# Filler products on TensorE in a 1,024-step recurrence, with a burst ahead of its loop

**Profiler page.** The page is one execution under the profiler, slowest core; times in us unless marked ns, Lnnn a source line. Parts: engine busy times, 40 slices in busy tenths (PEclk is TensorE's granted clock), DMA queues, the critical chain, the costliest instruction groups (busy, mean ns, idle before and its releaser), DMA issues. The chain is left out here.

```text
span 4285.2 us, 106668 instructions
## 1 busy us (share of the span) xinstructions
PE 3439.2 (80%) x42622; PEld 1931.6 (45%) x42622; DVE 2433.5 (57%) x3696; ACT 1711.6 (40%) x3362; POOL 521.8 (12%) x475
## 2 busy tenths in 40 slices
PE   0489999999999999999984655599999986555554
PEld 0244454444544445444431345466666652222222
DVE  7256766666676666766535743388888854211211
ACT  0234444444444444444423300055555544333332
POOL 0001111111111111111112100022222210000000
PEclk9689999999999999999997656699999998555555
DMA  6544444445444444443405100000000000000000
GB/s 124 106 126 112 115 119 113 122 110 126 117 107 126 106 122 116 119 124 99 109 15 117 43 4 5 9 11 10 15 10 10 15 6 0 0 20 20 0 20 20
DMA packets 119704, 285.61 MB, mean 67 GB/s; under 512 B 42795, under 2 KB 51123, under 8 KB 115219
## 3 DMA queue, kind: packets, MB, share of 16 engines
q1 hardware_dynamic: 115923, 269.07, 25.1%
q0 software_dynamic: 3392, 10.89, 1.1%
HBM read 49.02 MB, written 25.37 MB: 17 GB/s over the span
## 5 line engine op out<-in xcount | busy, mean ns | idle before, releaser
L481 PE MATMUL ps<-conv_hi,cw_glu_hi 128*128 128x512 f16 x2048 | 778.1, 380 | 2.2 <-DVE conv_lo L717 2.2
L482 PE MATMUL ps<-conv_lo,cw_glu_hi 128*128 128x512 f16 x2048 | 776.2, 379 | 0.0
L483 PE MATMUL ps<-conv_hi,cw_glu_lo 128*128 128x512 f16 x2048 | 776.2, 379 | 0.0
L1926 PE MATMUL ps<-rn_yx,fw_vw 128*32 128x32 f32 x4096 | 329.6, 252 | 317.6 <-ACT rn_yx L1937 315.4
L1926 PEld LDWEIGHTS ps<-rn_yx,fw_vw 128*32 128x32 f32 x4096 | 192.3, 140 | 455.0 <-ACT rn_yx L1937 452.6
L1937 ACT ACTIVATE rn_yx<-ps 64x32 f32<-64x32 f32 x1024 | 195.6, 191 | 426.3 <-PE ps L1926 426.1
L474 PE MATMUL ps<-conv_zz,cw_toep 64*32 64x64 f32 x16384 | 294.4, 223 | 57.8 <-DMA conv_zz<-conv_zw 43.4
L474 PEld LDWEIGHTS ps<-conv_zz,cw_toep 64*32 64x32 f32 x16384 | 253.9, 110 | 182.9 <-issue 182.9
L713 DVE STREAM_TRANSPOSE conv_y<-conv_zw 128x512 f32<-128x512 f32 x256 | 159.4, 680 | 294.1 <-ACT conv_zw L573 293.4
L481 PEld LDWEIGHTS ps<-conv_hi,cw_glu_hi 128*128 128x128 f16 x2048 | 200.0, 98 | 264.2 <-issue 48.1
L482 PEld LDWEIGHTS ps<-conv_lo,cw_glu_hi 128*128 128x128 f16 x2048 | 200.5, 98 | 261.8 <-issue 64.5
(11 more groups left out here) (336 smaller groups left out, 5592.6 us busy)
## 6 DMA issues: line engine op xcount, KB each, us to landing
conv_zz<-conv_zw SPq DMA_DIRECT2D x768, 132.0 KB, 2.4
conv_z<-conv_zs SPq DMA_DIRECT2D x64, 1024.0 KB, 5.0
conv_zz<-conv_zw SPq DMA_DIRECT2D x256, 131.9 KB, 2.4
conv_xio<-in_x_dram SPq DMA_DIRECT2D x64, 256.0 KB, 4.0
prep_xall<-in_x_dram SPq DMA_DIRECT2D x8, 1024.0 KB, 28.8
conv_tokens<-conv_xio POOLq DMA_DIRECT2D x32, 256.0 KB, 2.9
aw_x<-conv_tokens SPq DMA_DIRECT2D x8, 1024.0 KB, 22.3
attn_residual<-tn_res SPq DMA_DIRECT2D x32, 256.0 KB, 3.1
```

The source lines that it names most:

```text
L481: pe.matmul(o, w.glu_hi[:, k, col], cell(t.hi, par, k, j), start=(k == 0), stop=False)
L482: pe.matmul(o, w.glu_hi[:, k, col], cell(t.lo, par, k, j), start=False, stop=False)
L483: return pe.matmul(o, w.glu_lo[:, k, col], cell(t.hi, par, k, j), start=False, stop=(k == CH - 1))
L1926: mm = pe.matmul(ps[k:k + Q, n % 8, 0:B], f.vw[:, k:k + Q], t.yx[:, n, :], start=True, stop=True)
```

**Old kernel.**

| what | value |
|---|---|
| median of 3 runs | 4286.66 us (4282.85 to 4289.26) |
| the profiled execution, its own time | 4286.8 us |
| its span | 4285.2 us |
| mean granted clock of TensorE | 0.862 |
| PE busy | 3439.2 us (80%) |
| ACT busy | 1711.6 us (40%) |
| first and last product of the recurrence start at | 3624.6 and 4269.3 us |

**Reference program.**

```python
def _L1_ffn_ref(x, W, V, gamma, beta):          # x: 32 x 1024 x 64
    Wx = jnp.einsum('bti,hi->bth', x, W)
    flat = Wx.reshape(B * T, H)
    mean = jnp.mean(flat, axis=0)
    var = jnp.var(flat, axis=0)
    Wx = ((flat - mean) * jax.lax.rsqrt(var + BN_EPS) * gamma + beta).reshape(B, T, H)
    Vt = V.T
    def step(yt, wx_t):
        yt = jax.nn.sigmoid(wx_t + yt @ Vt)
        return (yt, yt)
    y0 = jnp.zeros((B, H), dtype=Wx.dtype)
    _, ys = jax.lax.scan(step, y0, jnp.swapaxes(Wx, 0, 1))
    return jnp.swapaxes(ys, 0, 1)
# ...
    t = t + _L1_ffn_ref(_ln_t(t), L1_ffn_W, L1_ffn_V, L1_ffn_gamma, L1_ffn_beta)
```

**Change tried.** Ahead of the loop TensorE issues 32 f16 products of 128 rows by 512 columns on a constant tile `filler` (memset to 0.5 by VectorE, which signals `zero` a second time), and in each of the 1,024 steps one more of them, right behind the step's own products. All write the last PSUM bank, which nothing reads. The step's own results cycle through four PSUM banks where it was eight.

```diff
--- before.py
+++ after.py
@@ -1908,23 +1908,28 @@
 def recurrence(nc, a, f, ps, out_d):
 
     NQ = 4
+    NS = 4
+    BURST = 32
     LOOPS = L // NCH
     with ExitStack() as ctx:
 
-        t = alloc(nc, ctx, "rn", dict(yx=([P, NCH, B], F32), up=([P, NH, HB], F32)))
+        t = alloc(nc, ctx, "rn", dict(yx=([P, NCH, B], F32), up=([P, NH, HB], F32), filler=([P, BK], F16)))
         s = sems(nc, ctx, "rn", "zero x pre y used dve out")
         with nc.Block() as block:
             @block.tensor
             def _(pe):
-                pe.wait_ge(s.zero, 1)
+                pe.wait_ge(s.zero, 2)
+                for _ in range(BURST):
+                    pe.matmul(ps[:, NBANK - 1, :], t.filler[:, 0:P], t.filler[:, :], start=True, stop=True)
                 with pe.Fori(0, LOOPS) as it:
                     for n in range(NCH):
                         if n % NH == 0:
                             pe.wait_ge(s.x, it * NB + n // NH + 1)
                         pe.wait_ge(s.y, ONE + it * NCH + n)
                         for k in range(0, C, Q):
-                            mm = pe.matmul(ps[k:k + Q, n % 8, 0:B], f.vw[:, k:k + Q], t.yx[:, n, :], start=True, stop=True)
+                            mm = pe.matmul(ps[k:k + Q, n % NS, 0:B], f.vw[:, k:k + Q], t.yx[:, n, :], start=True, stop=True)
                         mm.then_inc(s.pre, 1)
+                        pe.matmul(ps[:, NBANK - 1, :], t.filler[:, 0:P], t.filler[:, :], start=True, stop=True)
 
             @block.scalar
             def _(act):
@@ -1934,7 +1939,7 @@
                         if n % NH == 0:
                             act.wait_ge(s.used, it * NB + n // NH + 1)
                         act.wait_ge(s.pre, it * NCH + n + 1)
-                        act.activation(t.yx[0:C, (n + 1) % NCH, :], ps[0:C, n % 8, 0:B], ACT.Sigmoid).then_inc(s.y, 1)
+                        act.activation(t.yx[0:C, (n + 1) % NCH, :], ps[0:C, n % NS, 0:B], ACT.Sigmoid).then_inc(s.y, 1)
 
             @block.vector
             def _(dve):
@@ -1967,6 +1972,7 @@
 
                 dve.sem_inc(s.used, NB)
                 dve.memset(t.yx[0:C, 0, :], 0.0).then_inc(s.zero, 1)
+                dve.memset(t.filler[:, :], 0.5).then_inc(s.zero, 1)
                 for u in range(NB):
                     fill(0, u)
                 with dve.Fori(0, LOOPS - 1) as it:
```

**Estimate beforehand.** The prediction took the loop as bound by a chain of 1,024 dependent steps, some 628 us. It summed 4286.7 - 82 (shorter steps) + 9 (burst) to about 4214 us, said 4220, range 4180 to 4268 us.

**Outcome.** The edit cost 3.9% of the run time.

The change makes the kernel slower: 4456.5 us (median of 4 runs, 4452.67 to 4458.19) against 4287.96 us (4282.85 to 4289.32), a ratio of 1.0394 with a 95% interval of 1.0376 to 1.0412. The profiled execution took 4458.19 us, its span is 4456.5 us.

What follows compares the result with a forecast made beforehand.

Steps and rivals of the forecast that it cites:

- the clock rises: In the 1,024-step loop, the filler makes TensorE busy in nearly the whole step, lifting its granted clock from 0.50.
- I expect a clock of 1.00: TensorE's granted clock in the loop, 0.50 before, would be 1.00 with the filler in each step.
- a lost clock would be a rare case, and cheap: Clock stays at or returns to 0.50: filler pushes each step by some 0.1 us, about 4390 us; chance of slower 0.12.
- the gain of a step at the high clock: Each loop step's path to the activation shrinks by 0.08 us, step 0.53 us; 1,024 steps save about 82 us.
- the burst costs 9 us: Ahead of the first step, 32 products take about 10 us; the first input fill hides 1 us, about 9 added.
- four PSUM banks instead of eight cost nothing: In the loop, the smaller PSUM ring adds no time, since each step waits for the one before.
- at the high clock the filler is hidden: In each step the filler begins at some 0.1 us and ends about 0.38 us later, before the next step at 0.53.

**Why the prediction was wrong.**

The forecast was 4220 us, a gain of 1.6%; the kernel took 4456.5 us, 3.9% more than before.

**Main cause.** The granted clock of TensorE was lost 37 us into the recurrence, at the turn from the first loop iteration of 64 steps to the second, and one filler in each step did not bring it back. At 1.2 GHz the 512-column filler doesn't fit into the wait that it was to fill: a step took 0.79 us instead of 0.61. With five more fillers issued behind the first step of each iteration, and nothing else changed, the clock stayed at 1.00 and the kernel took 4227.85 us, 0.9863 of before (0.9846 to 0.9879): 229 us hang on the turn.

**Right, but not by the work named: the clock rises.** The burst lifted it from 0.50 to 1.00, and the first 64 steps ran at 1.00. The prediction put the clock down to the filler in each step, which makes TensorE busy nearly all the time. That filler kept the clock up to the turn, but once the clock was low it didn't lift it in 770 us.

**Wrong, the step that failed: "I expect a clock of 1.00", taken from one step for the whole loop.** The reading looked at a step in the middle of an iteration, where TensorE would be busy nearly all the time. Every 64 steps there is another kind of step: ScalarE loads its table for 1.28 us, and the time from one set of products to the next was 1.78 us in the kernel before instead of 0.61. The prediction's own figure shows the gap: it put the loop at 628 us, 1,024 steps of 0.61 us, while the first and the last product of the recurrence start 644.7 us apart. The missing 17 us are the 15 turns. The Trainium skill, page "ScalarE: Activation LUTs", section "What ACT_TABLE_LOAD costs", gives about 1283 ns for such a load; the trace has 1283 ns for each of the 16. In the changed kernel the turn left TensorE idle for 1.18 us, and the clock fell at that stretch's end.

**Wrong: a lost clock would be a rare case, and cheap.** The prediction named this way to a slower kernel, gave it 0.12, and priced it at 0.1 us for each step and 4390 us. The loss happens once and is for good: with a single filler the clock stayed at 0.50 for the other 15 iterations, while the profile showed PE busy for 197 of 200 us. The price was 0.18 us for each step: the next products started 0.23 us after the activation's end, against 0.06 us before. With the filler cut to 256 columns the step was back at 0.61 us at the same low clock and the kernel at 4289.92 us, so the price hangs on the filler's length. Part of it could have been had ahead of time: products of 512 columns start 0.43 us apart at the low clock, in the burst and in the kernel before (2776.18, 2776.61 and 2777.04), and the filler begins 0.26 us behind the step's own products. That makes a step of 0.69 us and a price of 0.08 us, near the 0.1 that was forecast. The other 0.10 us pass between the filler's 0.43 us and the next products, and their cause stays open. The Trainium skill, page "TensorE: Matmul & The Clock Gate", section "Back-to-back issue gap", puts the distance between such products at the columns divided by 1.2 GHz at the low clock, 427 ns for 512; the trace agrees with 0.43 us.

**A little off: the gain of a step at the high clock.** 0.08 us was forecast and 0.068 measured (0.613 to 0.545), since the activation started 0.31 us after the products, not 0.28. For some 1,008 steps outside the turns that is 69 us instead of 82.

**Right: the burst costs 9 us.** The first step started 8.4 us later, and 6 to 10 us later in the other kernels with the burst. With the burst alone, one run was 7.2 us above the median of before, whose runs spread over 14 us.

**Right: four PSUM banks instead of eight cost nothing.** The kernel with the 256-column filler has the four banks and the second memset too, and its step at the low clock is the 0.61 us of before.

**Right: at the high clock the filler is hidden.** Steps with the filler took 0.545 us, and so did the first ones after the burst in the kernel with no filler at all. Two fillers were not hidden: a step of 0.72 us, and 4404.49 us at a clock of 1.00 throughout.

With the measured gain of a step the forecast's own sum is 4286.7 - 69 + 9 = 4227 us, and 4227.85 us is what the kernel took whose turns were filled by five more fillers. So the sum holds for a loop that stays at the high clock, and the idle stretch that was left out of the reading turned the sign.

**Other explanations.** The filler's constant data is not the reason: with real data the kernel took 4458.51 us and lost the clock at the same turn. That nothing inside the loop can lift a low clock is ruled out too: with two fillers in each step and no burst the clock was at 1.00 from the fourth step on.

**What stays open.** Whether the length of the idle stretch alone decides, or also how full the steps around it are. With two fillers in each step an idle stretch of 0.81 us didn't cost the clock, but there both differ. A shorter idle stretch with one filler wasn't tried. The clock also fell without a long idle stretch: with 256 columns in each step it was gone after 11 steps, and with no filler after five, far from a turn.

**What to carry to other kernels.**

Before work is added to keep an engine's clock up, look at the loop's turn and not only at a step in its middle: one idle stretch in 64 steps decided between 0.986 and 1.039 of the time before. Size filler work for the low clock as well: if it fits into the wait there (256 columns here), a step costs no more than before when the clock is lost; if it doesn't, the filler itself becomes the critical path. The half filler is no gain either, since it didn't hold the clock. And judge the outcome by the granted clock, not by busy time, which was 197 of 200 us at half speed.

**What the runs showed of the hardware.**

- Between the turns the loop stayed at whichever clock it had. With one filler of 512 columns in each step of 0.545 us the clock was 1.00 as long as no turn came (35 us in the change, the whole loop where five more fillers filled each turn). At the low clock the same step took 0.79 us, and the clock stayed at 0.50 for the remaining 770 us. Since the slower step also brings the filler less often, these runs don't show that holding a clock takes less work than lifting it. The Trainium skill, page "TensorE: Matmul & The Clock Gate", section "What's actually happening", says that "the default state is throttled, and activity releases the throttle"; the burst agrees, and so does the loop with two fillers and no burst, from 0.50 to 1.00 in each.
- With one filler in each step the clock fell at the end of an idle stretch of 1.18 us, in the change and in its copy with real data. With two fillers in each step it stood at 1.00 through idle stretches of 0.81 us.
- A busy PE in the profile doesn't tell the clock: it was 10.00 of 10 us at a clock of 1.00 and 197.14 of 200 us at 0.50.
